# Mask written by the scalar engine instead of TensorE for part of the heads, and fewer, later key and value transfers

## The edit

For octets 1, 2 and 3 of batches 2 and 3 (six of the twelve in the steps) the four mask matmuls are left out. The scalar engine copies the mask, prepared once as `mask_sums` in an area that has become free, into the banks: three banks in the slot two after the shift of the octet before, the fourth in the slot of the scores, once the octet before has been weighed. The keys of a batch come in by four transfers of 64 KB instead of eight, its values by one of 64 KB instead of four. The x, keys and values of batches 2 and 3 are issued behind weights 5 and 7, and 9 and 11, instead of between weights 2 and 5. In `values` the sums' matmuls come ahead of the values'.

```diff
@@ -87,6 +87,8 @@
 
 
 OCTET_AT = {OCTS * b + o: [6 + 6 * o, SLOTS + 1 + 7 * o, 2 * SLOTS + 1 + 7 * o][b - 1] for b in range(1, B) for o in range(OCTS)}
+
+MASKED = [q for q in OCTET_AT if q >= 2 * OCTS and q % OCTS]
 SCORE = {at: q for q, at in OCTET_AT.items()}
 SHIFT = {at + 3: q for q, at in OCTET_AT.items()}
 VALUE = {at + 5: q for q, at in OCTET_AT.items()}
@@ -94,6 +96,10 @@
            (3, 0): (SLOTS + 32, SLOTS + 38), (3, 1): (2 * SLOTS + 30, 2 * SLOTS + 35)}
 TURN = {turn: norm for norm, (turn, back) in NORM_AT.items()}
 BACK = {back: norm for norm, (turn, back) in NORM_AT.items()}
+
+
+def masked(q):
+    return q in MASKED
 
 
 def build(nc, xq, xr, kd, vd, mask, sel, scales, w1, w3, w2, out):
@@ -136,6 +142,8 @@
         max_rows = sb("max_rows", [P, 2, S], F32R)
 
         tops = sb("tops", [P, 2, 4, 4, 8])
+
+        mask_sums = tops[:, :, :, :, :].rearrange("p j r k z -> p (j r k z)")
         e = sb("e", [P, 3, 4, S])
 
         mask_raw = e[:, 1, 0, :]
@@ -199,9 +207,11 @@
         rows_done = sem("rows_done")
         s_half = sem("s_half")
         s_done = sem("s_done")
+        masks_in = sem("masks_in")
         m_done = sem("m_done")
         sh_done = sem("sh_done")
         e_done = sem("e_done")
+        mask_scaled = sem("mask_scaled")
         v_done = sem("v_done")
         a_done = sem("a_done")
         r_done = sem("r_done")
@@ -233,6 +243,17 @@
         def tokens(b, j):
             return slice(b * S + j * TILE, b * S + (j + 1) * TILE)
 
+        line = GROUPS * HALVES * P
+
+        def key_rows(b, r):
+
+            at = kd.offset + b * P * line + r * (16 * line + 32)
+            return bass.AP(kd.tensor, at, [[64 * line, 2], [line, 16], [P, GROUPS * HALVES], [1, 32]])
+
+        def value_rows(b):
+
+            return bass.AP(vd.tensor, vd.offset + b * P * line, [[P, 4], [line, 32], [4 * P, OCTS], [1, 32]])
+
         block = ctx.enter_context(nc.Block())
 
         @block.sync
@@ -243,18 +264,11 @@
                     sp.dma_start(xs[:, :, tokens(b, j)], xr[b, :, :, j * TILE:(j + 1) * TILE]).then_inc(in_x[2 * b + j], 16)
 
             def load_keys(b):
-                pairs = kd[b].rearrange("(w r d) x (q t) -> w r d x q t", w=2, r=4, q=4)
                 for r in range(4):
-                    for w in range(2):
-                        row = 32 * r + 16 * w
-                        sp.dma_start(kt[row:row + 16, b, :, :], pairs[w, r, :, :, r, :]).then_inc(in_k[b], 16)
+                    sp.dma_start(kt[32 * r:32 * r + 32, b, :, :], key_rows(b, r)).then_inc(in_k[b], 16)
 
             def load_values(b):
-                groups = vd[b].rearrange("p (o w h) c -> p o w h c", w=2, h=2)
-                for w in range(2):
-                    for half in range(HALVES):
-                        row = 64 * w + 32 * half
-                        sp.dma_start(vp[row:row + 32, b, :, :], groups[0:32, :, w, half, 0:32]).then_inc(in_v[b], 16)
+                sp.dma_start(vp[:, b, :, :], value_rows(b)).then_inc(in_v[b], 16)
 
             def load_weights(k):
                 for kind in range(3):
@@ -280,17 +294,13 @@
             load_x(1)
             load_keys(1)
             load_values(1)
-            load_weights(2)
-            load_x(2)
-            load_weights(3)
-            load_keys(2)
-            load_values(2)
-            load_weights(4)
-            load_x(3)
-            load_keys(3)
-            load_values(3)
-            for k in range(5, len(LOADS)):
+            for k in range(2, len(LOADS)):
                 load_weights(k)
+                if k in (5, 9):
+                    load_x((k + 3) // 4)
+                if k in (7, 11):
+                    load_keys((k + 1) // 4)
+                    load_values((k + 1) // 4)
                 if k >= CHUNKS and (k - CHUNKS) % LATER == RAW - 1:
                     store((k - CHUNKS) // LATER)
             store(B - 1)
@@ -392,13 +402,16 @@
                 b, o = divmod(q, OCTS)
                 if o == 0:
                     pe.wait_ge(xn_done, 2 * (b + 1))
-                    pe.wait_ge(in_k[b], 16 * 8)
+                    pe.wait_ge(in_k[b], 16 * 4)
+                if not masked(q):
+                    for r in range(4):
+                        if r == 3:
+
+                            pe.wait_ge(a_done, q)
+                        pe.matmul(s_ps[:, r, 0:S], select, mask_split[:, :], start=True, stop=False, skip_group_check=True)
                 for r in range(4):
-                    if r == 3:
-
-                        pe.wait_ge(a_done, q)
-                    pe.matmul(s_ps[:, r, 0:S], select, mask_split[:, :], start=True, stop=False, skip_group_check=True)
-                for r in range(4):
+                    if masked(q) and r in (0, 3):
+                        pe.wait_ge(masks_in, 2 * MASKED.index(q) + 1 + (r == 3))
                     last = pe.matmul(s_ps[:, r, 0:S], keys(b, o, r), xn[32 * r:32 * r + 32, o, :], start=False, stop=False,
                                      skip_group_check=True)
                 last.then_inc(s_done, 1)
@@ -415,15 +428,16 @@
             def values(q):
                 b, o = divmod(q, OCTS)
                 if o == 0:
-                    pe.wait_ge(in_v[b], 16 * 4)
+                    pe.wait_ge(in_v[b], 16)
 
                 pe.wait_ge(e_done, q + 1 if b > 0 else q // 2 * 2 + 2)
                 dst = o_bank(q)
+
                 for r in range(4):
-                    pe.matmul(dst[32 * r:32 * r + 32, 0:S], vp[:, b, o, :], e[:, q % 3, r, :], start=True, stop=True)
+                    pe.matmul(dst[32 * r:32 * r + 32, S:2 * S], ones_p[:, :, :].rearrange("p w d -> p (w d)"),
+                              e[:, q % 3, r, :], start=True, stop=True)
                 for r in range(4):
-                    last = pe.matmul(dst[32 * r:32 * r + 32, S:2 * S], ones_p[:, :, :].rearrange("p w d -> p (w d)"),
-                                     e[:, q % 3, r, :], start=True, stop=True)
+                    last = pe.matmul(dst[32 * r:32 * r + 32, 0:S], vp[:, b, o, :], e[:, q % 3, r, :], start=True, stop=True)
                 last.then_inc(v_done, 1)
 
             def attention(slot):
@@ -501,7 +515,7 @@
             token_masks(0, [s_ps[:, r, :] for r in range(4)])
             back(0, 0, 0)
             token_masks(1, [f_ps[:, r, :] for r in range(2)])
-            pe.wait_ge(in_k[0], 16 * 8)
+            pe.wait_ge(in_k[0], 16 * 4)
             token_scores(0)
             back(0, 0, 1)
             pe.wait_ge(xn_done, 2)
@@ -722,6 +736,16 @@
                 src = s_ps[:, :, 0:S] if q >= OCTS else FOURS[q // 2][:, :, q % 2 * S:q % 2 * S + S]
                 act.activation(e[:, q % 3, :, :], src, ACT.Exp, scale=SCALE).then_inc(e_done, 1)
 
+            def masks_of(q):
+
+                act.wait_ge(e_done, q)
+                act.activation(s_ps[:, 0:3, 0:S], mask_sums.unsqueeze(1).broadcast_to([P, 3, S]), ACT.Copy).then_inc(masks_in, 1)
+
+            def last_mask_of(q):
+
+                act.wait_ge(a_done, q)
+                act.activation(s_ps[:, 3, 0:S], mask_sums, ACT.Copy).then_inc(masks_in, 1)
+
             def dequantise(k, kind):
                 raw = w_raw[:, kind, k % RAW, :, :]
                 act.wait_ge(in_w[kind][k % RAW], 16 * (k // RAW + 1))
@@ -747,6 +771,10 @@
                             high_half(b, j)
                 if slot - 1 in SHIFT:
                     exponent(SHIFT[slot - 1])
+                if slot - 2 in SHIFT and masked(SHIFT[slot - 2] + 1):
+                    masks_of(SHIFT[slot - 2] + 1)
+                if slot in SCORE and masked(SCORE[slot]):
+                    last_mask_of(SCORE[slot])
 
             def step(n):
                 for third in range(3):
@@ -765,11 +793,8 @@
 
             act.wait_ge(in_ident, 16)
             act.activation(ident[:, :], sel_raw[:, HALVES, :], ACT.Copy, scale=-1.0).then_inc(ident_done, 1)
-            pairs = kd[0].rearrange("(w r d) x (q t) -> w r d x q t", w=2, r=4, q=4)
             for r in range(4):
-                for w in range(2):
-                    row = 32 * r + 16 * w
-                    act.dma_start(kt[row:row + 16, 0, :, :], pairs[w, r, :, :, r, :]).then_inc(in_k[0], 16)
+                act.dma_start(kt[32 * r:32 * r + 32, 0, :, :], key_rows(0, r)).then_inc(in_k[0], 16)
             act.wait_ge(in_mask, 16)
             act.activation(mask_split[:, :], mask_raw[:, :], ACT.Copy).then_inc(const_act, 1)
             act.wait_ge(in_sel, 16)
@@ -784,6 +809,8 @@
             dequantise(0, 2)
             act.wait_ge(top_turned, 2)
             act.activation(top_rows, f_ps[:, 0, 0:S], ACT.Copy).then_inc(rows_done, 1)
+            act.activation(mask_sums, mask_raw[:, :], ACT.Copy, scale=1.0 / SCALE).then_inc(mask_scaled, 1)
+            act.wait_ge(mask_scaled, 1)
             exponent(0)
             exponent(1)
             exponent(2)
```

## The computation

```python
x = x + xattn(layernorm(x), ctx, ctx, mask)    # 32 heads of 16, 8 key/value heads
#   scores = einsum('bsgrd,btgd->bgrst', xq, xk) / 4 + mask
#   probs = softmax(scores); out = einsum('bgrst,btgd->bsgrd', probs, xv)
n = layernorm(x)
x = x + (silu(n @ w1.T) * (n @ w3.T)) @ w2.T   # w = wq * scale of its 128 x 128 block
```

## Where the time went without the edit

| | |
|---|---|
| time, median of 3 runs (range) | 347.25 us (346.45 to 347.62) |
| profiled execution: time / span | 347.44 / 345.6 us |
| TensorE matmul busy | 324.3 us, 94% of the span |
| VectorE busy | 183.2 us, 53% |
| ScalarE busy | 188.7 us, 55% |
| GpSimd busy | 182.2 us, 53% |
| exponent of an octet (L723), 128 x 1024 | 1.03 us each |
| chain that ended last: TensorE / sync queue / VectorE / issue | 85% / 3% / 3% / 2% |
| mask matmuls in the steps (L400) | 48, start to end 280 ns each (median) |
| keys: transfers of the sync queue / the scalar queue | 24 / 8, 32 KB each |
| values: transfers | 16, 16 KB each |

### One profiled run, no edit

The page is one execution under the profiler, slowest core; times in us unless marked ns, Lnnn a source line. Parts: engine busy times, 40 slices in busy tenths (PEclk is TensorE's granted clock), DMA queues, the critical chain, the costliest instruction groups (busy, mean ns, idle before and its releaser), DMA issues.

```text
span 345.6 us, 7410 instructions
## 1 busy us (share of the span) xinstructions
PE 324.3 (94%) x2767; PEld 294.9 (85%) x2767; DVE 183.2 (53%) x403; ACT 188.7 (55%) x526; POOL 182.2 (53%) x230
## 2 busy tenths in 40 slices
PE   7898688389999989999999999999999999999996
PEld 3666388379989989998999999899899999999995
DVE  2547666166785954557556635566664513333332
ACT  2358276489979822444756432374575413666640
POOL 5242857376877881235644840326536812466650
PEclk9999899969999999999999999999999999999999
DMA  6842135642554340103222230222321401232101
GB/s 180 232 119 83 37 89 156 192 109 80 137 150 109 93 132 22 63 30 84 71 65 61 62 93 0 66 54 65 94 64 30 123 31 63 63 91 93 33 1 61
DMA packets 30547, 29.20 MB, mean 84 GB/s; under 512 B 12720, under 2 KB 19376, under 8 KB 30512
## 3 DMA queue, kind: packets, MB, share of 16 engines
q1 hardware_dynamic: 28336, 28.47, 29.3%
q10 hardware_dynamic: 2176, 0.26, 0.5%
HBM read 26.63 MB, written 2.10 MB: 83 GB/s over the span
## 4 chain that ended last, share of the span: by engine, by line
PE 85%; DVE 3%; SPq 3%; POOL 2%; ACT 2%; issue 2%; DMA 1%; ACTq 1%; POOLq 0%; DVEq 0%
PE f_ps L456 16%; PE f_ps L458 15%; PE f_ps L457 15%; PE f_ps L474 8%; PE f_ps L475 7%; PE f_ps L476 7%; PE s_ps L423 2%; PE s_ps L402 2%; PE s_ps L425 2%; SPq L250 2%; PE s_ps L400 2%; PE s_ps L411 2%; PE s_ps L325 1%; ACTq L772 1%; PE s_ps L316 1%
## 5 line engine op out<-in xcount | busy, mean ns | idle before, releaser
L850 POOL TENSOR_TENSOR w_lo<-w_raw,w_hi 128x512 fp32r<-128x512 f32 x87 | 111.5, 1292 | 51.0 <-DVE w_hi L641 35.7
L456 PE MATMUL f_ps<-xn_hi,w_hi 128*128 128x256 f32 x448 | 129.9, 290 | 1.8 <-issue 1.4
L458 PE MATMUL f_ps<-xn_lo,w_hi 128*128 128x256 f32 x448 | 126.6, 282 | 0.0
L457 PE MATMUL f_ps<-xn_hi,w_lo 128*128 128x256 f32 x448 | 126.4, 282 | 0.0
L731 ACT ACTIVATE w_raw<-w_raw,scl 128x128 f32<-128x128 f32 x348 | 107.7, 390 | 7.7 <-DMA w_raw<-w_dram 7.7
L456 PEld LDWEIGHTS f_ps<-xn_hi,w_hi 128*128 128x128 f32 x448 | 85.4, 191 | 10.4 <-issue 9.8
L457 PEld LDWEIGHTS f_ps<-xn_hi,w_lo 128*128 128x128 f32 x448 | 85.5, 191 | 0.0
L458 PEld LDWEIGHTS f_ps<-xn_lo,w_hi 128*128 128x128 f32 x448 | 85.3, 190 | 0.0
L863 POOL TENSOR_TENSOR h_lo<-h,h_hi 128x256 fp32r<-128x256 f32 x56 | 41.4, 740 | 73.5 <-ACT h_hi L764 59.5
L618 DVE SCALAR_TENSOR_TENSOR tg<-th,f_ps 128x256 f32<-128x256 f32 x56 | 23.5, 420 | 84.3 <-ACT th L755 84.2
L474 PE MATMUL f_ps<-h_hi,w_hi 128*128 128x256 f32 x224 | 64.1, 286 | 0.0
(11 more groups left out here) (115 smaller groups left out, 302.4 us busy)
## 6 DMA issues: line engine op xcount, KB each, us to landing
w_raw<-w_dram SPq DMA_DIRECT2D x87, 256.0 KB, 2.7
xs<-xr_dram SPq DMA_DIRECT2D x8, 256.0 KB, 4.3
out_dram<-xs SPq DMA_DIRECT2D x8, 256.0 KB, 2.3
kt<-kd_dram SPq DMA_DIRECT2D x24, 32.0 KB, 2.7
kt<-kd_dram ACTq DMA_DIRECT2D x8, 32.0 KB, 4.6
vp<-vd_dram SPq DMA_DIRECT2D x16, 16.0 KB, 2.1
e<-mask_dram SPq DMA_DIRECT2D x1, 128.0 KB, 3.8
e<-sel_dram SPq DMA_DIRECT2D x1, 128.0 KB, 3.6
```

The source lines that it names most:

```text
L456: pe.matmul(dst, w_hi[:, ring, kind, o, :], xn_hi[:, b % 2, o, :], start=(o == 0), stop=False)
L457: pe.matmul(dst, w_lo[:, ring, kind, o, :], xn_hi[:, b % 2, o, :], start=False, stop=False)
L458: last = pe.matmul(dst, w_hi[:, ring, kind, o, :], xn_lo[:, b % 2, o, :], start=False, stop=(o == OCTS - 1))
L850: pool.tensor_tensor(w_lo[:, slot, kind, :, :], w_raw[:, kind, k % RAW, :, :], w_hi[:, slot, kind, :, :].bitcast(F32), ALU.subtract).then_ ...
```

## Expected

TensorE, busy 94% of the span, was taken as the bound nearly everywhere. Gains of 5.8 + 2.1 + 2.8 + 1.0 = 11.7 us, less 2 us given back, made 337.5 us, range 334.5 to 342.5.

## On the chip

Slower: a run takes 4.8% more time than it did.

The changed kernel took 363.75 us (median of 4 runs, 362.35 to 365.02), the kernel before 347.41 us (346.45 to 347.62). The ratio is 1.0475, 95% interval 1.0428 to 1.0523. The forecast was 337.5 us with a range of 334.5 to 342.5 us. The profiled execution took 364.44 us, with a span of 362.6 us.

What follows compares the result with a forecast made beforehand.

Steps and rivals of the forecast that it cites:

- the hole: TensorE's single wait for the exponent at 69.0 us, behind late weights on the sync queue; expected to go, 5.8 us.
- term of 1.0 us gained at the start: Start: four fewer key issues on the scalar queue free it earlier to round the mask TensorE awaits; 1.0 us.
- The only rival in which the transfers do harm: Mask copies delay ScalarE's work and are awaited by TensorE, merged transfers land late, hole stays: 353 us; slower 0.03.
- 2.1 us of half clock: Behind the hole, 69.8 to 75.0 us: clock 0.53, matmuls every 0.21 us, not 0.12; about 2.1 us more gained.
- The masks: Six head octets lose four matmuls each on TensorE, 24 at a spacing of 0.12 us: 2.8 us gained.
- The give-back: ScalarE, 78% busy from 75 to 130 us, loses its pause; last bank's copy may be awaited: 2 us given back.

## Review

### Why the prediction was wrong

**The main cause.** The kernel became slower because each merged key transfer was described with an outermost extent of 2 on the source side (two groups of 16 rows, 64 rows apart), and such a transfer took several times as long to issue as well as to land. By the packet counts it is carried on 2 of the 16 DMA engines. With the rows of every merged transfer, keys and values, at one spacing and the rest kept ("wide" below), the kernel took 335.4 us instead of 363.75 us. One spare row that gave the keys an outermost extent of 2 again brought it to 361.2 us; spare rows that made it 8 gave 341.4 us. The scalar queue's packets beyond the data were 2, 8 and 16 for each key transfer at source extents of 2, 8 and 32, and 16 before the change. That they count engines is an inference. The packet records of the trace agree with it: of the scalar queue's 2048 data packets at most 4 were under way at once in both kernels with extent 2, 13 at extent 8, 16 in the wide kernel and 18 before the change. The Trainium skill, page "DMA: Bandwidth & Descriptors", section "Why a DMA increments its semaphore by 16 and not by 1", states this rule: the number of engines is the largest up to 16 that divides the outermost extent of both sides, and only the engines used post a completion, while the issuing sequencer writes the rest of the 16. By that rule the keys get 2 engines and the values 4. The packet counts here agree for both: 2 beyond the data for each key transfer, and the 600 packets that the sync queue lost come out only with 4 for each transfer of values.

**The step that failed.** The forecast counted transfers and gave the merged ones no price of their own. It knew that ScalarE cannot round the mask, for which TensorE waits, until its key issues are through, and that weights stand behind the sync queue's issues. But it took a merged issue to be no longer than a small one of 0.6 us, so four instead of eight were to save 1.0 us at the start, and five instead of twelve to help the hole go. A merged key issue took 2.4 us in the median on the sync queue and 4.7 us on the scalar queue, up to 6.9 and 6.8. So the term of 1.0 us gained at the start became 16.0 us lost, and of the 7.9 us forecast for the hole and its clock nothing came. The only rival in which the transfers do harm, 353 us, had them landing late so that the hole stays. It had nothing for the start, where most of the loss lies, and was 10.8 us too low.

**Where the loss lies.** By the traces of the two kernels, the changed one lost 60.47 - 44.45 = 16.0 us ahead of the feed-forward steps, nothing from there to step 10 (67.83 against 67.80 us) and 76.25 - 74.37 = 1.9 us from there to step 24. It gained 1.0 us up to step 38. That makes the 17.0 us between the spans of 345.6 and 362.6 us.

**The start.** ScalarE issues batch 0's keys ahead of rounding the mask, in program order. Before, eight issues held it for 5.3 us and the mask was rounded at 8.0 us; after, four held it for 17.6 us and the mask was rounded at 20.3 us, and the keys landed only at about 27.1 us. The transposes in the first feed-forward step began at 60.47 us instead of 44.45, 16.0 us later. With the eight small transfers of batch 0 put back alone, the kernel took 345.4 us, 18.4 us less.

**The hole.** Before the change TensorE waited 5.8 us once, for an exponent of ScalarE that stood behind weights, which stood behind the last batch's transfers. The forecast took this, and 2.1 us of half clock behind it, to go away. That a free sync queue removes the hole was right. With wide merged transfers the same piece of work (from the transposes of the first step to those of step 10, counted from 0) took 102.46 - 42.50 = 59.96 us, against 112.25 - 44.45 = 67.80 us before: 7.84 us, against 7.9 forecast. Not all of it need be the hole's: with the mask copies alone, which copy nothing in this piece, it was 0.57 us shorter too. In the changed kernel it took 67.83 us. Four narrow key transfers and one of values held the sync queue for 11.0 us ahead of weights 8, and the hole came back at 98.7 us (3.8 us), with a second one at 134.5 us (2.2 us) behind the last batch's transfers. Later places alone are not the whole remedy either: with small transfers in the later places that piece took 61.54 us, and the kernel 341.0 us.

**The masks.** The forecast was 2.8 us for 24 matmuls taken off TensorE. The mask copies alone gave 2.3 us (346.76 to 344.42 us). In the two traces of that pair the heads' stretches became 0.99 us shorter for each of the two batches, 2.0 us in all; the other 1.0 us between these spans (345.6 and 342.6 us) lies ahead of the first octet without mask matmuls, so no copy into the banks made it. The price of the matmuls was right: from the last matmul ahead of an octet's scores to the first behind them each of the six octets saves 0.47 to 0.48 us, 2.8 us together. What the term left out is that the second such octet of each batch lost about 0.4 us again between its scores and its shift, for which VectorE's maxima came late. The copies took 0.81 and 0.39 us on ScalarE, where 0.8 and 0.4 were estimated. That run also had the new order of the matmuls in `values`; its share was not measured.

**The give-back.** The forecast gave back 2 us for a fuller ScalarE. They were hardly needed: in the kernel with wide transfers TensorE was busy all of 60 to 110 us with ScalarE 88% busy. There the sum ahead of the give-back (5.8 + 2.1 + 2.8 + 1.0 = 11.7 us) stands against a span shorter by 345.6 - 333.9 = 11.7 us: 1.95 us at the start, 7.84 us for the hole, 2.0 us for the masks. That the totals agree to a tenth is luck, since the start gave 0.95 us more than its term and the masks 0.8 us less. With the give-back the forecast of 337.5 us is 2.1 us above the 335.4 us of that kernel. So it would have been a good one for wide transfers, and it was wrong in what a transfer of extent 2 costs.

**Against the wide kernel.** By the traces, the changed kernel lost against the one with wide transfers 60.47 - 42.50 = 18.0 us ahead of the first step, 67.83 - 59.96 = 7.9 us up to step 10 and 76.25 - 73.36 = 2.9 us up to step 24. Unrounded these make 28.7 us, which is the whole difference between the spans.

### What to carry to other kernels

Before merging transfers, look at the outermost extent that the merged description leaves on each side: 2 cost 26 us here against 32 with everything else kept, and a change of the layout on the host (rows at one spacing) removed it. A transfer that is slow to issue stops the engine that issues it, with all its later work and all later transfers of its queue, so keep doubtful ones off an engine that has work the others wait for. Packets beyond the data's own, divided by the number of transfers, gave 2, 8 and 16 here for extents of 2, 8 and 32, so they are worth counting on a page of the profile.

### What the runs showed that was not expected

- The duration of an issue is no constant: for 64 KB in 512 pieces it was 0.65 us at an extent of 32, 1.2 us at 8 and 4.3 to 4.7 us at 2 (medians of the scalar queue's four at the start). The sync queue's median at 2 was 2.4 us, for values at an extent of 4 also 2.36 us behind such keys, but 0.68 us for the first values, issued ahead of all keys of that queue. So a queue that is still full from earlier narrow transfers seems to be what an issue waits for; that was not tried by itself.
- A granted clock of 1.00 in a view can also mean that the trace has no record of the clock there. Four 128x512 mask matmuls show it, in the changed kernel, in the kernel with the spare row between the halves and in the kernel with wide transfers (start, us, engine, line, operation; idle time before it in brackets):

```profile
21.54 2.04 PE L345 MATMUL s_ps<-sel_p,mask_split 128*128 128x512 f32 x4 [14.67 <-DVE mask_split L694]
...
22.65 2.04 PE L345 MATMUL s_ps<-sel_p,mask_split 128*128 128x512 f32 x4 [14.14 <-DVE mask_split L694]
...
8.33 1.16 PE L345 MATMUL s_ps<-sel_p,mask_split 128*128 128x512 f32 x4 [0.91 <-DVE mask_split L694]
```

The changed kernel has a record of 0.50 from 11.7 to 25.3 us, the wide one a record of 1.00 from 4.5 to 38.7 us, and the durations fit them. In the kernel with the spare row the clock's records begin only at 37.5 us, and the views count 1.00 ahead of that, though the same four matmuls took 2.04 us, as at 0.50. Before the change the records begin at 13.3 us, and the four at 9.2 us took 2.04 us too. So the durations have to be read beside the clock, and the mean clocks of runs (0.995 with the spare row, 0.953 in the changed kernel) compare only where both have records.
